# Rotating the software pipeline of a gated two-layer kernel: small loads in ScalarE's queue, slots on VectorE, probabilities normalised in three parts

### Which function is being tuned?

```python
# x: (16, 128, 128), ctx: (16, 77, 128)
x = x + tanh(g_xattn[0]) * xattn0(layernorm(x), ctx, ctx, W_out, b_out)   # one head
x = x + tanh(g_ffn[0]) * ffn0(layernorm(x), ...)      # 16 experts of 32, top 4 by sigmoid
x = x + tanh(g_xattn[1]) * xattn1(layernorm(x), ctx, indicators, Wq, Wk, Wv, Wo)   # 16 heads of 64
x = x + tanh(g_ffn[1]) * ffn1(layernorm(x), ...)      # 8 experts, top 2, capacity C each

def ffn1(x, Wg, W1, b1, W2, b2):      # T = 2048 tokens
    gates = softmax(xf @ Wg.T); topw, topi = top_k(gates, 2)
    e_ord = topi.T.reshape(-1)
    cnt = (cumsum(one_hot(e_ord)) - one_hot(e_ord))[e_ord]
    pos = where(cnt < C, cnt, C)
    buf = zeros((E, C + 1, D)).at[e_ord, pos].add(xf[tok_ord])[:, :C]
    h = gelu(einsum('ecd,edh->ech', buf, W1) + b1)
    y = einsum('ech,ehd->ecd', h, W2) + b2
    return sum of topw * y[e_ord, pos] over each token's two experts
```

### What was edited?

The eight small loads go from the sync queue to the start of ScalarE's. The six slot operations go from GpSimd to VectorE. The probabilities are normalised in three parts (heads 0 to 3, 10 to 15, 4 to 9), each with its own reciprocal, and the three rounds of transposes wait for all three. The pipeline has 26 steps in place of 27, with all four engines' lists in another order, other lags and other PSUM banks. The last expert's row tile 0 is computed ahead of its last two hidden products. The last pieces have 6, 5, 3 and 2 blocks in place of 4 each, and 120 products without use run in place of 135 ahead of the experts. The diff, cut to its core (of the new orders, VectorE's first 20 entries and GpSimd's whole list):

```diff
-    WARM_START, WARM_EXPERTS, WARM_HIDDEN = 44, 135, 22
+    WARM_START, WARM_EXPERTS, WARM_HIDDEN = 44, 120, 22
...
-    STEPS = range(-5, NB + 6)
-    G_MORE = {-4: 2, 1: 4, 2: 2}
-    G_AT = {i: (1, 1, G_MORE.get(i, 0)) for i in range(-5, 15)}
+    STEPS = range(-4, NB + 6)
+    G_MORE = {-4: 2, -3: 2, 0: 2, 1: 4}
+    G_AT = {i: (1, 1, G_MORE.get(i, 0)) for i in range(-4, 15)}
...
-    FOLD = -5
+    RECIP_RANK, NORM_RANK = [0, 2, 1], [1, 2, 0]
+    FOLD = -4
     VALUES = -2
-    VALUES_BIAS = VALUES - 3
+    VALUES_BIAS = VALUES + 0
     assert sum(map(sum, G_AT.values())) == (NB // GB - G_FIRST) * NH
     assert sum(map(sum, VO_AT.values())) == 4 * NT
...
+        PIECES = ((0, 6), (6, 11), (11, 14), (14, NB))
...
-            for g, at_g in ((t["g_xattn"], 0), (t["g_ffn"], 2), (t["rscale"], 4)):
-                n = g.shape[1]
-                sp.dma_start(gates[:, at_g:at_g + n], g.broadcast_to([P, n])).then_inc(S.ld_gates, 16)
-            sp.dma_start(bout[:, :], t["bout"].broadcast_to([P, D])).then_inc(S.ld_gates, 16)
...
-            for dst, name in ((selT, "selT"), (wgT, "wgT"), (ind, "ind"), (b1, "b1")):
-                sp.dma_start(dst[:, :], t[name]).then_inc(S.ld_w, 16)
...
-            def normalise(i, b):
-                pool.wait_ge(S.ri1_ready, b + 1)
-                at(pool, S.p1_ta, b)
-                at(pool, S.p1_tb, b)
-                at(pool, S.p1_tc, b)
-                if b == 0:
-                    pool.wait_ge(S.init_rows, 32 * NE)
-                pool.tensor_tensor(p1n[:, :].rearrange("p (k h) -> p h k", h=NH), p1[:, :, :],
...
-            def slots(i, b):
...
+            def normalise(j, b):
+
+                h = slice(HCUT[j], HCUT[j + 1])
+                pool.wait_ge(S.ri1_ready, 3 * b + RECIP_RANK[j] + 1)
+                if NORM_RANK[j] == 0:
+                    at(pool, S.p1_ta, b)
+                    at(pool, S.p1_tb, b)
+                    at(pool, S.p1_tc, b)
+                    if b == 0:
+                        pool.wait_ge(S.init_rows, 32 * NE)
+                pool.tensor_tensor(p1n[:, :].rearrange("p (k h) -> p h k", h=NH)[:, h, :], p1[:, h, :],
+                                   ri1[:, h, None].broadcast_to([P, HCUT[j + 1] - HCUT[j], NK]), ALU.mult).then_inc(S.p1n_ready, 1)
+
...
-                run(normalise, i, -1)
-                run(scatter, i, 2)
-                run(rstd1, i, -5)
-                run(rstd3, i, 0)
-                run(rstd2, i, -3)
-                run(slots, i, 1)
-                run(token_row, i, 0)
+                run(normalise_b, i, 2)
+                run(rstd1, i, -2)
+                run(scatter, i, 5)
+                run(rstd3, i, 3)
+                run(rstd2, i, 0)
+                run(token_row, i, 4)
+                run(normalise_c, i, 1)
+                run(normalise_a, i, 1)
...
+                if q == 0:
+                    pe.wait_ge(S.g_dve, 6)
+                if q == 1:
+                    pe.wait_ge(S.g_act, 8)
...
+                pe.wait_ge(S.p1n_ready, 3 * b + 3)
...
-            def y_last(e, n):
+            def y_last(e, n, tiles):
 
                 pe.wait_ge((S.w2_load0, S.w2_load1)[n], 8 * (e - n) + 16)
                 pe.wait_ge(S.yw_ready, ST * e)
-                for s in range(ST):
+                for s in tiles:
                     pe.wait_ge(S.h_ready, 2 * MC * e + (MC if s < 2 else 2 * MC))
...
-            hidden(NE - 1, 1, H_LAST[MC:], MC)
-            y_last(NE - 1, 1)
+            hidden(NE - 1, 1, H_LAST[MC:MC + 2], MC)
+            y_last(NE - 1, 1, range(1))
+            hidden(NE - 1, 1, H_LAST[MC + 2:], MC + 2)
...
+            for g, at_g in ((t["g_xattn"], 0), (t["g_ffn"], 2), (t["rscale"], 4)):
+                n = g.shape[1]
+                act.dma_start(gates[:, at_g:at_g + n], g.broadcast_to([P, n])).then_inc(S.ld_gates, 16)
+            act.dma_start(bout[:, :], t["bout"].broadcast_to([P, D])).then_inc(S.ld_gates, 16)
+            for dst, name in ((ind, "ind"), (selT, "selT"), (wgT, "wgT"), (b1, "b1")):
+                act.dma_start(dst[:, :], t[name]).then_inc(S.ld_w, 16)
...
-                if EXP_RANK[j] == 0:
-                    at(act, S.p1n_ready, n)
+                at(act, S.p1n_ready, 3 * n - 2 + NORM_RANK[j] if n > 0 else 0)
...
-            def recip1(i, b):
-                dve.wait_ge(S.p1_exp, 3 * b + 3)
-                at(dve, S.p1n_ready, b)
-                dve.reciprocal(ri1[:, :], sum1[:, :]).then_inc(S.ri1_ready, 1)
+            def recip1(j, b):
+
+                h = slice(HCUT[j], HCUT[j + 1])
+                dve.wait_ge(S.p1_exp, 3 * b + EXP_RANK[j] + 1)
+                at(dve, S.p1n_ready, 3 * b - 2 + NORM_RANK[j] if b > 0 else 0)
+                dve.reciprocal(ri1[:, h], sum1[:, h]).then_inc(S.ri1_ready, 1)
+
...
+            def slots(i, b):
+                k = 1 + b
+                dve.wait_ge(S.pos_ready, k)
+                dve.wait_ge(S.carry_ready, k)
+                at(dve, S.sidx_ready, b)
+                dve.tensor_tensor(slot[:, :, :], pos[:, :, :], sgn[:, :, :], ALU.mult).then_inc(S.slot_a, 1)
+                dve.wait_ge(S.slot_a, k + 1)
+                dve.tensor_tensor(pos[:, 1, :], pos[:, 1, :], carry[:, 0, :], ALU.add).then_inc(S.slot_c, 1)
+                dve.tensor_tensor(slot[:, :, :], slot[:, :, :], slot0[:, :, :], ALU.add).then_inc(S.slot_b, 1)
+
+                own_wait(dve)
+                dve.wait_ge(S.slot_c, k)
+                dve.tensor_scalar(over[:, :, :], pos[:, :, :], float(CAP), BIG, ALU.is_ge,
+                                   ALU.mult).then_inc(S.slot_d, 1)
+                dve.wait_ge(S.slot_b, k)
+                dve.wait_ge(S.slot_d, k)
+                dve.tensor_tensor(slot[:, :, :], slot[:, :, :], over[:, :, :], ALU.add).then_inc(S.slot_e, 1)
+                dve.wait_ge(S.slot_e, k)
+                dve.tensor_tensor(slot[:, :, :], slot[:, :, :], oh[:, :, :], ALU.mult).then_inc(S.slot_f, 1)
...
+                run(top_recip, i, 1)
+                run(meanvar2, i, 2)
+                run(weights0, i, 1)
+                run(recip1_a, i, 3)
+                run(p1T_b, i, 4)
+                run(gate_weight, i, 6)
+                run(slot_pos, i, 6)
+                run(norm1, i, 0)
+                run(carry_on, i, 6)
+                run(weighted, i, 1)
+                run(norm2, i, 2)
+                run(recip1_c, i, 3)
+                run(max0, i, -2)
+                run(slots, i, 6)
+                run(slot_index, i, 6)
+                run(rows_norm, i, 5)
+                run(recip1_b, i, 3)
+                run(norm0, i, -3)
+                run(add1, i, -1)
+                run(xnT1_low, i, 0)
...
-                b = slice(NB // 4 * q, NB // 4 * (q + 1))
+                b = slice(*PIECES[q])
```

More of the change, by code:

```diff
@@ L536, in scatter, with normalise_a, normalise_b, normalise_c @@
+            def normalise_a(i, b):
+                normalise(0, b)
+            def normalise_b(i, b):
+                normalise(1, b)
+            def normalise_c(i, b):
+                normalise(2, b)
             def scatter(i, b):
@@ L798, in xn2_t, with scores_a @@
                 pe.wait_ge(S.xn2, b + 1)
+                weights_read(pe, B2, 2 * (i - FOLD))
+                bank_read(pe, i, (S.hw_ready, 1, 1, 1, 0), (S.p1_exp, 3, 1, 3, 0), (S.xnT2, 1, 1, 2, 1), (S.hw_ready, 1, 1, 1, 1), (S.p1_exp, 3, 1, 3, 1))
+                pe.transpose(B2[:, 0:P], xn[2][:, :], ident[:, :]).then_inc(S.xn2_t, 1)
+            def scores_a(i, b):
+                pe.wait_ge(S.xnT2, b + 1)
+                weights_read(pe, B2, 2 * (i - FOLD))
+                bank_read(pe, i, (S.xnT2, 1, 1, 2, 1), (S.hw_ready, 1, 1, 1, 1), (S.p1_exp, 3, 1, 3, 1), (S.xnT2, 1, 1, 2, 2), (S.hw_ready, 1, 1, 1, 2))
+                scores(0, b, B2)
@@ new lines, in scores_b, with scores_c @@
+            def scores_b(i, b):
+                pe.wait_ge(S.xnT2, b + 1)
+                at(pe, S.gf_act, through(items(G_AT, i, 0).stop, 0))
+                bank_read(pe, i, (S.xnT3, 1, 1, 6, 0), (S.p1_exp, 3, 3, 3, 1), (S.xnT3, 1, 1, 6, 1))
+                scores(1, b, B3)
+            def scores_c(i, b):
+                pe.wait_ge(S.xnT2, b + 1)
+                at(pe, S.vr_ready, through(items(VO_AT, i - 1, 2).stop, 1))
+                weights_read(pe, B5, 2 * (i - FOLD))
+                bank_read(pe, i, (S.x1_ready, 1, 1, 0, 0), (S.p1_exp, 3, 2, 3, 1), (S.x1_ready, 1, 1, 0, 1))
+                scores(2, b, B5)
@@ new lines, in probs_a, with probs_b @@
+            def probs_a(i, b):
+                pe.wait_ge(S.p1n_ready, 3 * b + 3)
+                at(pe, S.gf_act, through(items(G_AT, i - 1, 2).stop, 1))
+                bank_read(pe, i, (S.er_ready, 1, 1, 1, 0), (S.p1T_a, 1, 1, 4, 1), (S.er_ready, 1, 1, 1, 1))
+                probs_t(0, B6).then_inc(S.p1_ta, 1)
+            def probs_b(i, b):
+                pe.wait_ge(S.p1n_ready, 3 * b + 3)
+                weights_read(pe, B0, 2 * (i - FOLD))
```

(128 more changed lines are left out.)

250 lines of the change are left out of this document (86 added, 164 removed).

### What does the profiler show before the change?

One profiled execution on the slowest core, in us unless ns is written; L12 is line 12 of the kernel. 1 busy time (PEld: TensorE's weight loads), 2 busy tenths in 40 slices (PEclk: granted clock), 3 DMA queues, 4 the chain that ended last, 5 costly groups with the idle time before them and its releaser, 6 DMA issues.

```text
span 333.9 us, 8409 instructions
## 1 busy us (share of the span) xinstructions
PE 307.1 (92%) x2233; PEld 264.3 (79%) x2233; DVE 200.9 (60%) x850; ACT 231.2 (69%) x995; POOL 185.6 (56%) x330
## 2 busy tenths in 40 slices
PE   7989799999999999999999999946699999999990
PEld 7879688688888888888888778646688999999950
DVE  2853657867777877787878777724312444434355
ACT  3579578999888988898889898741206666666500
POOL 3041413633487678767876878867620555665550
PEclk9999799999999999999999999987599999999998
DMA  7599836323260263233513633640032444441747
GB/s 284 210 262 340 344 128 200 82 95 108 79 200 29 85 220 93 112 111 93 188 37 93 217 95 88 195 172 29 16 81 67 127 128 132 127 133 53 286 149 251
DMA packets 41774, 47.90 MB, mean 143 GB/s; under 512 B 4054, under 2 KB 32871, under 8 KB 39984
## 3 DMA queue, kind: packets, MB, share of 16 engines
q1 hardware_dynamic: 38848, 42.31, 40.2%
q0 software_dynamic: 2304, 4.00, 3.5%
q10 hardware_dynamic: 576, 1.05, 0.8%
HBM read 25.75 MB, written 21.97 MB: 143 GB/s over the span
## 4 chain that ended last, share of the span: by engine, by line
PE 68%; DMA 9%; issue 6%; POOL 6%; ACT 4%; DVE 3%; SPq 2%; POOLq 1%; DVEq 0%; ACTq 0%
PE bank L976 10%; PE bank L714 9%; PE bank L725 8%; PE bank L719 4%; PE bank L794 4%; DMA stage<-in_wo 4%; DMA slots<-rows,sidx 3%; PE bank L647 3%; PE bank L957 3%; PE bank L648 2%; PE bank L649 2%; POOL slots L547 2%; PE bank L958 2%; PE bank L959 2%; PE bank L679 2%
## 5 line engine op out<-in xcount | busy, mean ns | idle before, releaser
L1104 ACT ACTIVATE p<-bank,nm 128x77 f32<-128x77 f32 x256 | 79.5, 361 | 0.9 <-POOL p1n L513 0.9
L1104 ACT ACTIVATION_READ_ACCUMULATOR p<-bank,nm 128x1 f32 x256 | 61.9, 242 | 0.0
L578 POOL DMA_INDIRECT both<-G,tok_u x30 | 30.0, 999 | 33.4 <-DVE G L1627 27.9
L725 PE MATMUL bank<-vo,p1T 128*128 128x128 f32 (+1 forms) x320 | 45.1, 281 | 0.0
L714 PE MATMUL bank<-G,xnT 128*128 128x462 f32 (+1 forms) x96 | 42.4, 523 | 0.0
L1237 ACT ACTIVATE G<-bank,b 128x270 f32<-128x270 f32 (+1 forms) x64 | 25.0, 485 | 24.5 <-PE bank L959 24.5
L513 POOL TENSOR_TENSOR p1n<-p,ri 128x1232 f32<-128x1232 f32 x16 | 37.2, 2324 | 8.7 <-DVE ri L1379 8.5
L725 PEld LDWEIGHTS bank<-vo,p1T 128*128 128x128 f32 (+1 forms) x320 | 41.2, 197 | 0.6 <-DVE p1T L1521 0.2
L547 POOL DMA_INDIRECT slots<-rows,sidx x32 | 33.8, 1057 | 9.8 <-issue 6.3
L486 POOL TENSOR_TENSOR ve<-mv,eps 128x1 f32<-128x1 f32 x48 | 9.5, 198 | 45.3 <-DVE mv L1304 45.2
L976 PE MATMUL bank<-stage,G 128*128 128x128 f32 (+1 forms) x280 | 33.6, 277 | 0.2
(11 more groups left out here) (186 smaller groups left out, 841.7 us busy)
## 6 DMA issues: line engine op xcount, KB each, us to landing
vo<-stage SPq DMA_DIRECT2D x9, 1024.0 KB, 4.7
vo<-vo SPq DMA_DIRECT2D x16, 576.0 KB, 4.5
stage<-in_w SPq DMA_DIRECT2D x16, 256.0 KB, 3.1
slots<-p1n SPq DMA_DIRECT2D x8, 264.0 KB
G<-slots SPq DMA_DIRECT2D x8, 264.0 KB
both<-G SPq DMA_DIRECT2D x2, 1024.0 KB, 8.3
last<-G SPq DMA_DIRECT2D x2, 1024.0 KB, 11.0
G<-both SPq DMA_DIRECT2D x2, 1024.0 KB, 6.5
```

Of the source, the lines that this page charges most:

```text
L578: pool.indirect_dma_start(rows_of, bass.IndirectOffsetOnAxis(ap=tok_u[n][0:k, s:s + 1], axis=0), ye[n][0:k, s, :], None, bounds_check=boun ...
L725: mm = pe.matmul(B7[:, 0:D], p1T[0:k, t, :], vo[b % 2][0:k, t, :], start=t == 0, stop=t == VT - 1)
L1104: last = act.activation(p1[:, h, :], bank[:, c:c + NK], ACT.Exp, bias=nm1[:, h:h + 1], accum_out=sum1[:, h:h + 1])
```

### How long did it take before?

| | before |
|---|---|
| time, median of 3 | 335.9 us |
| the profiled execution's own time / its span | 335.67 us / 333.9 us |
| busy: PE, DVE, ACT, POOL | 307.1, 200.9, 231.2, 185.6 us |
| TensorE clock granted, mean | 0.966 |
| PE busy in 40 to 60, 60 to 80, 80 to 200 us | 19.27 of 20, 19.44 of 20, 20.00 in each 20 |
| PE busy in 200 to 220, 220 to 240 us (clock) | 17.66 (1.00), 11.29 (0.64) of 20 |
| `p1n` on GpSimd, 16 times | 2324 ns each |

### What happened to the run time?

New time over old: 1.0163, so slower.

The changed kernel takes 341.97 us (median of 10 runs, 341.21 to 343.96) against 336.96 us of the kernel before in runs beside it (10 runs): ratio 1.0163, 95% interval 1.012 to 1.0205. The change makes the kernel slower by about 5 us. The profiled execution took 342.13 us.

A forecast was written before the change was run, and what follows sets the result against it. The prediction took TensorE to be full from about 64 to 200 us, with chains of waits setting the pace at the two ends. Terms -1.5 - 1.2 - 3.5 + 0.7 = -5.5 us gave 330.4 us, range 325.0 to 336.5.

The forecast's parts named there:

- another order gives nothing in this stretch: From about 64 to 200 us: TensorE full at 20.00 of 20 us, no product removed, so no gain, only possible loss.
- The rival: Full steps: VectorE's strict order holds TensorE up 0.8 us in each of 12, about 340 us; slower given 0.13.
- Over 90% busy: VectorE in the full stretch: about 1.6 us more work per 11 us step, the reason given for holding TensorE up.
- Drain: Pipeline's end, where chains of waits set the pace: 1.2 us off its last step, 3.5 us off three earlier rounds.
- the last step: Last carry to index, 2.72 us, mostly waiting for GpSimd's slots: VectorE needs 1.5 us, so 1.2 us go.
- three earlier rounds: Earlier in the drain, slots queue on GpSimd behind scatters and a normalising: moving them saves 1.2 us each, 3.5 us.
- Start: Kernel start: weights `wo` issued earlier, ending TensorE's 1.38 us wait, and one step fewer to fill the pipeline: 1.5 us off.
- End: Last expert: tile 0 ahead of two hidden products delays ScalarE's gated biases after the last Gelu, and the first put: plus 0.7 us.

### Why was the prediction wrong?

**The main cause.** The kernel became slower, not faster, above all because the slot operations were put on VectorE at a place where TensorE has to wait for what stands behind them. In each full step (the eight from the first block's positions to the ninth's) VectorE takes a maximum that waits for a product of TensorE, then does six slot operations and their index, then the rows that TensorE transposes next. The rows end mostly 2.46 us after that maximum's start, and TensorE would come to them after 2.23 us, as it did with the slots back on GpSimd, where they ended after 1.08. So it starts that transpose 0.3 us late, and the next one, of what VectorE normalises behind the rows, 0.2 us later still. The full steps went from 11.17 to mostly 11.65 us, 4.2 us in eight of them. With the slots back on GpSimd alone (339.33 us) they were 11.16 us; with the slots still on VectorE but moved ahead of the maximum (339.59 us), 11.16 us too.

**The step that failed: "another order gives nothing in this stretch", and so nought in the sum.** The full stretch got no term, although the same paragraph said that it could only lose. I looked at whether the engines had room (TensorE 20.00, VectorE 15.85 of 20 us) and not at what stands between two waits in VectorE's strict list. The rival, VectorE holding TensorE up in each full step, is what happened: I priced it at 0.8 us in each of 12 steps and 340 us, it came at 0.5 us in each of eight (4.2 us), and I gave a slower kernel 13 in 100. That the time, 341.97 us, lies near the rival's is partly luck, since the drain and the end missed too. Even the rival's reason was only half right. "Over 90% busy" isn't it: with the slots moved forward VectorE was busy 18.72 of 20 us and TensorE lost nothing in the full steps. Nor does TensorE's own busy time show the loss: it was 19.86 of 20 us in the changed kernel, and 20.00 with the slots alone moved in the old order, where each full step was 0.25 us longer.

**What the busy time hid.** Of the stretch's 2.46 us, about 0.5 are no work at all. The first slot operation of blocks 0 to 7 took 0.68 to 0.71 us in place of 0.17, since it started beside a part of GpSimd's normalising and ended with it; VectorE's record shows that time as busy. This agrees with the Trainium skill, SBUF — State Buffer, section "Who interferes with whom": a VectorE instruction with two inputs in SBUF contends with a GpSimd instruction that reads SBUF, and whichever issues first keeps the other out until it is done. Before, the slots ran on GpSimd itself, one after the normalising and never beside it. By an estimate from the changed kernel's trace, without these 0.53 us the rows would end 1.93 us after the maximum's start and the next normalised input 2.25, ahead of TensorE's 2.23 and 2.37; no run shows whether the six operations alone would fit. A run that made the normalising wait for the slots only moved the hold to the rows (1.00 us in place of 0.41) and took 343.78 us.

**Drain: the mechanism was right in part, the size was not.** I took 1.2 us for the last step: from the last block's running count (the carry) to its slot index it is now 1.44 us, 2.72 before, 1.28 less, and the first expert starts 1.07 us earlier after the last positions. About half of the 1.28 is the new order's: with the slots back on GpSimd it is 2.03 us. The 3.5 us that I took from three earlier rounds, where the slots queue behind scatters and the normalising, did not come. Blocks 8 to 11 got 2.8 us longer, and blocks 11 to 15 only 0.8 us shorter. Slot operations of blocks 8 to 11 were held too (0.94 and 0.49 us), but 1.4 of the 2.8 us remain with the slots on GpSimd and are not explained. Against the changed kernel with the slots back on GpSimd, the slots on VectorE won 2.0 us in blocks 11 to 15 and 0.5 behind them, and lost 4.5 in the full steps and 1.5 in blocks 8 to 11; the new order took back 1.2 us of the first win.

**Start: 1.5 us taken, 0.7 got in the profiled run, and that not shown to be more than chance.** The first block's positions come at 90.02 us in place of 90.72, and at 90.00 to 91.09 in the five other kernels with the new loads. TensorE's wait for `wo` (1.38 us) is gone as forecast. But with the small loads in ScalarE's queue from the first moment, the 512 KB of `wk`, issued at 1.25 us as before, come later: TensorE waits 1.9 to 3.2 us for them in all six kernels that have the small loads there, and 0.6 in both that have them in the sync queue. In the changed kernel the next stages make this loss good.

**End: right in kind, and one term missing.** I took 0.7 us for tile 0 ahead of the last hidden products; it cost 1.06 us, and 1.05 came back when that alone was undone. The uneven last pieces got no term. The first add starts 3.80 us after the loads' issue (3.52 before), because it waits for six blocks in place of four; from the first put to the end it is 16.83 us in place of 16.02, and with even pieces it was 15.94.

**The account.** With the slots on GpSimd, tile 0 and the pieces as before, and all else as changed, the kernel took 337.23 us, 1.0059 of the kernel before (1.0026 to 1.0093), against 1.0163 for the whole change. The slots and the end are thus the larger part of the loss. In the traces, putting the slots back alone won 3.1 of the 6.4 us (337.2 in place of 340.3 us): what they had lost in the first eleven steps, less what they had won in the drain. The rest lies in the last blocks, with the new order and the three-part normalising, and what in them costs that stays open.

### What carries over to other kernels?

Before operations are moved to an engine that has room, look up in the trace what stands on both sides of the new place in that engine's list: if a wait for the bottleneck is ahead of it and something that the bottleneck waits for is behind it, add up the stretch between the two and compare it with the bottleneck's own way from one to the other (here 2.46 against 2.23 us). What is over is paid in each step, here with a wait for the next operation on top; with the same work three places earlier the full steps paid nothing. Look also at what the neighbour runs at that moment, since the time for which it holds an operation up is recorded as busy: the slot operation that took four times its usual time, and ended with GpSimd's, was waiting, not working. And work put ahead of a chain's last link can delay everything that waits for that link: the row tile ahead of the last Gelu delayed the last expert's first put by 1.05 us.

### What did the runs show of the hardware that was not expected?

- Several VectorE operations with all inputs in SBUF took longer beside GpSimd's normalising: a 128x16 product 0.70 us in place of 0.17, a 128x16 sum 2.23 us beside the undivided one, the 128x256 rows 0.63 to 1.20 in place of 0.41, a 128x128 normalisation 0.63 in place of 0.30. Not all did: the index's reduction (0.16 us) and a reciprocal (0.17), whose inputs lie in SBUF too, took their usual time beside it, as did an add that reads one input from PSUM (0.34).
- With small loads in a second queue, a large load issued at the same time came later: the 512 KB of `wk` landed 7.8 to 8.1 us after the span's start in place of 5.6 and 6.4, and TensorE waited 1.9 to 3.2 us for them in place of 0.6.
